# Earlier statistics, a corner corrected ahead of the residual, and a last pair stored in three parts

## What was changed

The chain starts seven groups ahead of its batch instead of five, and the statistics run 15 groups ahead instead of 13. TensorE sums means three groups after the chain's start and spreads five after it (before: two and three), and VectorE's steps are placed later in the chain. A fourth batch gets a special start. GpSimd corrects the corner of each group as soon as its first DCT has been split, ahead of the residual; the residual waits for that, and the store waits for the residual alone. The last group's residual is done in two halves, and the last pair goes out as one half and two quarters.

```diff
-FIRST_CHAINS = (-4, 0, 5)
+FIRST_CHAINS = (-4, 0, 5, 11)
-CHAIN_PLACES = {(0, 2): [0], (1, 1): [1, 2], (1, 2): [3, 4], (2, 1): [5, 6, 7, 8], (3, 1): [9], (3, 2): [10, 11, 12],
-                (4, 0): [13, 14]}
+CHAIN_PLACES = {(0, 2): [0], (2, 1): [1, 2], (2, 2): [3, 4], (4, 1): [5, 6, 7, 8], (5, 2): [9], (6, 0): [10, 11, 12],
+                (6, 2): [13, 14]}
-               5: (15, 17), 6: (17, 18), 7: (18, 20), 8: (20, 22), 9: (22, 23), 10: (23, 24)}
-TOTAL_PLACES = (2, 3)
-ROOT_PLACE = 4
-FIRST_ROOTS = (0, 3, 8)
-CHAIN_AHEAD = 5
+               5: (15, 17), 6: (17, 18), 7: (18, 20), 8: (20, 22), 9: (22, 23), 10: (23, 24), 11: (24, 25), 12: (25, 27),
+               13: (27, 28), 14: (28, 30), 15: (30, 31), 16: (31, 32)}
+TOTAL_PLACES = (3, 5)
+ROOT_PLACE = 6
+FIRST_ROOTS = (0, 3, 8, 14)
+CHAIN_AHEAD = 7
 STATS_AHEAD = CHAIN_AHEAD + BATCH
...
             def store(g):
                 s = slot(g) // PAIR
-                sp.wait_ge(out_done, g // PAIR + 1)
+                sp.wait_ge(added, g + 1)
...
-            for g in range(SINGLE_LOADS - LOAD_AHEAD, groups + RESIDUAL_LAG):
+            for g in range(SINGLE_LOADS - LOAD_AHEAD, groups):
                 step(g)
+            store_part(groups - 2, 0, IMAGES)
+            store_part(groups - 1, 0, IMAGES // 2)
+            store_part(groups - 1, IMAGES // 2, IMAGES // 2)
...
             def residual(g):
...
+                dve.wait_ge(mean_off, g + 1)
+                if g == groups - 1:
+                    dve.wait_ge(y_first_half, 1)
+                    residual_part(g, slice(0, BANK)).then_inc(last_half, 1)
                 dve.wait_ge(y_done, g + 1)
...
             def take_mean_off(g):
-                s, (m, b, i) = slot(g) - 1, place_in_batch(g - 1)
-                corner = x_ring[0:1, s:s + PAIR, 0:COLS:P]
-                shift = dc_shift[0:1, b, i:i + PAIR]
+                s, (m, b, i) = slot(g), place_in_batch(g)
+                corner = x_ring[0:1, s, 0:COLS:P]
+                shift = dc_shift[0:1, b, i:i + 1]
                 pool.wait_ge(chain_done, (m + 1) * CHAIN)
-                pool.wait_ge(added, g + 1)
                 pool.sem_inc(waits_passed)
-                nc.gpsimd.tensor_tensor(corner, corner, shift.unsqueeze(2).broadcast_to([1, PAIR, IMAGES]),
-                                        ALU.add).then_inc(out_done, 1)
-
-            for g in range(groups + MEAN_LAG):
-                if inside(g):
-                    low_of_t(g)
-                if inside(g - MEAN_LAG) and (g - MEAN_LAG) % PAIR == PAIR - 1:
-                    take_mean_off(g - MEAN_LAG)
+                nc.gpsimd.tensor_tensor(corner, corner, shift.broadcast_to([1, IMAGES]),
+                                        ALU.add).then_inc(mean_off, 1)
+
+            for g in range(groups):
+                low_of_t(g)
+                take_mean_off(g)
...
-            for g in range(8, groups + RESIDUAL_LAG):
+            for g in range(8, 13):
+                step(g)
+            stage1(13)
+            total_means(3)
+            stage2(11)
+            total_spreads(3)
+            for g in range(14, groups + RESIDUAL_LAG):
                 step(g)
```

More of the change, by code:

```diff
@@ L44 @@
 RESIDUAL_LAG = 2
-MEAN_LAG = RESIDUAL_LAG + 2
 T_GAIN = 64.0
@@ L147, in build @@
         added = sem("added")
-        out_done = sem("out_done")
+        mean_off = sem("mean_off")
+        y_first_half = sem("y_first_half")
+        last_half = sem("last_half")
         block = ctx.enter_context(nc.Block())
@@ L193, in store, with store_part @@
                 ).then_inc(stored[s], 16)
+            def store_part(g, first, images):
+                s, i = slot(g) // PAIR, g % PAIR * IMAGES + first
+                if first + images < IMAGES:
+                    sp.wait_ge(last_half, 1)
+                else:
+                    sp.wait_ge(added, g + 1)
+                sp.dma_start(
+                    pairs_out[g // PAIR][:, i:i + images, :],
+                    x_ring[:, slot(g), first * P:(first + images) * P].rearrange("p (i w) -> p i w", w=P),
+                ).then_inc(stored[s], 16)
             def step(g):
                 if g % PAIR == PAIR - 1:
-                    if inside(g):
+                    if inside(g) and g != groups - 1:
                         store(g)
@@ L212, in _ @@
                 load_one(g)
-            for g in range(SINGLE_LOADS - LOAD_AHEAD, groups + RESIDUAL_LAG):
+            for g in range(SINGLE_LOADS - LOAD_AHEAD, groups):
                 step(g)
+            store_part(groups - 2, 0, IMAGES)
+            store_part(groups - 1, 0, IMAGES // 2)
+            store_part(groups - 1, IMAGES // 2, IMAGES // 2)
             for s in range(RING // PAIR):
-                sp.wait_ge(stored[s], groups // RING * 16)
+                sp.wait_ge(stored[s], (groups // RING + (2 if s == RING // PAIR - 1 else 0)) * 16)
         @block.vector
@@ L284, in stats_chain @@
                     if batch >= RATES:
-                        dve.wait_ge(out_done, starts[batch - RATES + 1] // PAIR)
+                        dve.wait_ge(mean_off, starts[batch - RATES + 1])
                     last = nc.vector.scalar_tensor_tensor(out=dc_shift[:, b, 0:n], in0=rstd[:, 0:n], scalar=-dc_of_ones * T_GAIN,
@@ L290, in residual, with residual_part @@
             def residual(g):
-                s, (m, b, i) = slot(g), place_in_batch(g)
+                m, _, i = place_in_batch(g)
                 if i == 0:
                     dve.wait_ge(chain_done, (m + 1) * CHAIN)
+                dve.wait_ge(mean_off, g + 1)
+                if g == groups - 1:
+                    dve.wait_ge(y_first_half, 1)
+                    residual_part(g, slice(0, BANK)).then_inc(last_half, 1)
                 dve.wait_ge(y_done, g + 1)
-                nc.vector.scalar_tensor_tensor(out=x_ring[:, s, :], in0=y_ps[g % 2][:, :],
-                                               scalar=undo[:, b, i:i + 1],
-                                               in1=x_ring[:, s, :], op0=ALU.mult, op1=ALU.add).then_inc(added, 1)
+                cols = slice(BANK, COLS) if g == groups - 1 else slice(0, COLS)
+                residual_part(g, cols).then_inc(added, 1)
+            def residual_part(g, cols):
+                s, (_, b, i) = slot(g), place_in_batch(g)
+                return nc.vector.scalar_tensor_tensor(out=x_ring[:, s, cols], in0=y_ps[g % 2][:, cols],
+                                                      scalar=undo[:, b, i:i + 1],
+                                                      in1=x_ring[:, s, cols], op0=ALU.mult, op1=ALU.add)
             def chain_at(g, place):
@@ L416, in stage2 @@
                     last = nc.tensor.matmul(into, low[:, cols], dh[:, :], start=False, stop=True, skip_group_check=True)
+                    if g == groups - 1 and i == IMAGES // 2 - 1:
+                        last.then_inc(y_first_half, 1)
                 last.then_inc(y_done, 1)
```

## What the kernel has to compute

```python
def _gn(v, G=32, eps=1e-5):
    B_, C_, H_, W_ = v.shape
    g = v.reshape(B_, G, C_ // G, H_, W_)
    m = jnp.mean(g, axis=(2, 3, 4), keepdims=True)
    s = jnp.var(g, axis=(2, 3, 4), keepdims=True)
    return ((g - m) / jnp.sqrt(s + eps)).reshape(v.shape)

def _L0_conv_ref(x):                      # Wx, Wy: 128 x 128 DCT matrices
    y = jnp.einsum('bchw,vw->bchv', x, Wx)
    return jnp.einsum('bchv,kh->bckv', y, Wy)

x = x + _L0_conv_ref(_gn(x))
```

## The kernel as it stood

| | |
|---|---|
| runs | 1708.86 us median (1701.4 to 1708.95, 3 runs) |
| profiled execution | 1706.9 us, its span 1705.1 us |
| TensorE busy | 1671.4 us (98%) |
| VectorE, ScalarE, GpSimd busy | 1406.0, 1245.3, 1139.0 us |
| transfers | 537 MB, 317 GB/s on average, DMA engines at 9 tenths or more in all slices but the last |
| TensorE waits for sums of means (L238) | 11.4 us in 10 waits, 5.6 us of it in the first 60 us |
| TensorE's granted clock | 1.00 from 100 to 1680 us |

### One profiled run, no edit

How to read it: one execution, slowest core, us unless ns; L and a number is a source line. 1 busy time by engine, 2 the same in 40 slices (tenths; PEclk the granted TensorE clock), 3 DMA queues, 4 the chain that set the end, 5 groups by cost and what they waited for, 6 DMA issues and landing times.

```text
span 1705.1 us, 50432 instructions
## 1 busy us (share of the span) xinstructions
PE 1671.4 (98%) x20740; PEld 1660.2 (97%) x20740; DVE 1406.0 (82%) x2513; ACT 1245.3 (73%) x2114; POOL 1139.0 (67%) x773
## 2 busy tenths in 40 slices
PE   6999999999999999999999999999999999999996
PEld 6999999999999999999999999999999999999996
DVE  7888888888888888888888888888888888888873
ACT  4677777777777777777777777777777777777774
POOL 3666666666666666666666666666666666666665
PEclk8999999999999999999999999999999999999998
DMA  9999999999999999999999999999999999999997
GB/s 276 315 322 317 327 315 324 314 323 327 323 318 321 319 308 327 324 330 323 322 319 327 315 326 319 315 321 322 317 324 321 321 323 319 323 320 321 314 309 221
DMA packets 667028, 540.20 MB, mean 317 GB/s; under 512 B 8240, under 2 KB 536752, under 8 KB 666800
## 3 DMA queue, kind: packets, MB, share of 16 engines
q1 hardware_dynamic: 666800, 536.97, 105.7%
HBM read 268.50 MB, written 268.44 MB: 315 GB/s over the span
## 4 chain that ended last, share of the span: by engine, by line
PE 87%; DMA 5%; DVE 3%; SPq 1%; ACT 1%; POOL 1%; issue 1%; POOLq 0%; ACTq 0%; DVEq 0%
PE t_ps L399 50%; PE y_ps L415 12%; PE y_ps L413 12%; PE y_ps L416 12%; DMA x_ring<-x_dram 5%; DVE part_stats L227 2%; PE chain_ps L422 2%; SPq L190 1%; POOL tl L370 1%; DVE x_ring L295 1%; ACT t_sb L344 1%; ACT th L344 1%; SPq L205 0%; POOL x_ring L380 0%; SPq L182 0%
## 5 line engine op out<-in xcount | busy, mean ns | idle before, releaser
L370 POOL TENSOR_TENSOR tl<-t_sb,th 128x1024 f16<-128x1024 f32 x512 | 1094.3, 2137 | 553.0 <-ACT t_sb L344 488.1
L399 PE MATMUL t_ps<-dct,x_ring 128*128 128x128 f32 x8192 | 1035.0, 280 | 7.9 <-DMA x_ring<-x_dram 6.1
L344 ACT ACTIVATE th<-t_ps,inverse 128x512 f16<-128x512 f32 x1024 | 703.9, 687 | 421.6 <-PE t_ps L399 420.9
L399 PEld LDWEIGHTS t_ps<-dct,x_ring 128*128 128x128 f32 x8192 | 960.9, 193 | 8.2 <-issue 6.0
L295 DVE SCALAR_TENSOR_TENSOR x_ring<-y_ps,undo,x_ring 128x1024 f32<-128x1024 f32 x512 | 656.4, 1282 | 232.4 <-PE y_ps L416 231.7
L413 PE MATMUL y_ps<-dh,th 128*128 128x128 f16 x4096 | 712.7, 219 | 1.4 <-DVE x_ring L295 1.4
L416 PE MATMUL y_ps<-dh,tl 128*128 128x128 f16 x4096 | 712.8, 219 | 0.0
L415 PE MATMUL y_ps<-dl,th 128*128 128x128 f16 x4096 | 712.8, 219 | 0.0
L344 ACT ACTIVATE t_sb<-t_ps,inverse 128x512 f32<-128x512 f32 x1024 | 705.0, 689 | 0.0
L227 DVE BATCH_NORM_STATS2 part_stats<-x_ring 128x6 f32<-128x512 f32 x1024 | 649.9, 677 | 29.4 <-DMA x_ring<-x_dram 29.2
L415 PEld LDWEIGHTS y_ps<-dl,th 128*128 128x128 f16 x4096 | 400.9, 98 | 5.9
(11 more groups left out here) (20 smaller groups left out, 136.6 us busy)
## 6 DMA issues: line engine op xcount, KB each, us to landing
out_dram<-x_ring SPq DMA_DIRECT2D x256, 1024.0 KB, 9.5
x_ring<-x_dram SPq DMA_DIRECT2D x254, 0.5 KB, 9.7
x_ring<-x_dram SPq DMA_DIRECT2D x4, 512.0 KB, 6.7
dct<-dct_dram SPq DMA_DIRECT2D x1, 64.0 KB, 1.8
```

Source lines behind the costliest of these rows:

```text
L344: last = nc.scalar.activation(into, t, ACT.Identity, scale=inverse[:, b, 1, i:i + 1])
L370: nc.gpsimd.tensor_tensor(tl[:, g % SPLIT_RING, :], t_sb[:, g % T_RING, :], th[:, g % SPLIT_RING, :], ALU.subtract).then_inc(tl_done, 1)
L399: last = nc.tensor.matmul(t_ps[n % T_BANKS][:, i % (BANK // P) * P:(i % (BANK // P) + 1) * P], x_ring[:, s, i * P:(i + 1) * P], dct[:, :], ...
```

## Expected

The prediction took transfers to bind almost as tightly as TensorE. It set 3.3 us lost to later loads against 3 to 4 us won at the end, nothing measurable: 1706 us, range 1695 to 1715.

## Measured

New time over old: 0.9955, so close to no change.

| | before | after |
|---|---|---|
| runs | 1704.63 us median (20 runs) | 1695.13 us median (1690.89 to 1706.39, 20 runs) |
| ratio, 95% interval | | 0.9955 (0.9943 to 0.9966) |
| profiled execution, its span | 1706.9, 1705.1 us | 1694.5, 1692.7 us |
| last matmul starts | 1693.32 us | 1686.05 us |
| from there to the end of the span | 11.8 us | 6.65 us |

The change makes the kernel faster by 0.45%, about 7.7 us; the medians lie 9.5 us apart, inside the interval, which is 5.8 to 9.7 us.

The account below looks back on a forecast made before the run.

Parts of the forecast that it names:

- The likeliest case: Whole kernel: 3.3 us lost against 3 to 4 us won, nothing measurable; 1706 us, within 0.5% given 0.60.
- Stores that wait for the residual alone go out no earlier: SyncE's stores: it runs pairs behind what it may store, so stores freed before the corner go out no sooner.
- The waits for sums of means come back as waits of the statistics: TensorE's 11.4 us of waits are no gain; statistics want loads two groups sooner, putting TensorE about 3.3 us later.
- Nothing else changes in the middle: Before the end: the sum held only the 3.3 us lost, with no further gain or loss.
- The end wins 3 to 4 us: After the last matmul: half a residual and no corner save about 1 us, a smaller last transfer 2 to 3.
- the smaller last transfer: Last store of the run: a quarter of the bytes was estimated to save 2 to 3 us.
- The strongest way to the other side: If SyncE waits for the corner, earlier stores let loads lead; sum waits and tail go, near 1695 us; over 0.5% faster: 0.27.

## Looking back

### Why the prediction was only half right

The likeliest case was 1706 us with nothing that can be measured, a loss of 3.3 us and a gain of 3 to 4 us; measured were 1695.13 us, 0.45% faster than before. The time lies 0.13 us inside the lower edge of the stated range, 1695 to 1715 us, and its sum did not bring it there. The forecast also stood on a median of three runs, 1708.86 us, which is 4.2 us above that of 20.

The main cause is the place at which TensorE asks for the sum of a batch's spreads (the second of its two small sums per batch of eight groups). Before, VectorE's reduction ended 0.06 us ahead of TensorE's weight load for the sum (819.07 and 819.13), and the distance from one batch's sum to the next, its period, was 25.965 us against 25.89 after, 0.075 us longer. Over 63 full batches that is 4.7 us; with the earlier chain alone moved, 3.6 us were measured. Asking five groups into the chain removes it. Asking at four in the changed kernel, which puts the ask as close behind the reduction as before and changes nothing else, took the time to 0.9996 of before, with a period of 26.035 us. The other part is the end, from the last matmul on, which is 5.1 us shorter; it counts because the later ask hides what the corner ahead of the residual costs in pace.

- *Stores that wait for the residual alone go out no earlier.* This held, but for the end: at 900 us SyncE had issued 131 stores after, of 134 that it might have, and 130 before. With only the corner (the one element of each image that GpSimd corrects) put ahead of the residual, the last load went out at 1624.5 us; with the corner behind the residual for all but one pair it went out at 1622.3, on another chip.
- *The waits for sums of means come back as waits of the statistics, and TensorE ends 3.3 us later.* This step failed. VectorE's waits for loads did grow, from 29 to 127 us, but TensorE did not pay: with the chain alone moved, VectorE waited 101 us for loads and the period fell to 25.89 us, the time to 0.998 of before. VectorE idled 232 us ahead of residuals for want of a product before, and 130 us after: the waits for loads took the place of that idle time, 261 us of both before and 257 after, and cost TensorE nothing. In the profiled pair loads were also sooner, the last at 1625.2 us after and 1636.5 before; on the chips of the experiments it went out at 1620.7 with the chain alone and 1622.3 with the old chain, so this is not what the chain brings.
- *Nothing else changes in the middle.* The sum had no term for the spreads at all. The list of waits showed 1.0 us for them, all in the first 60 us, and TensorE's busy row showed no gap; the loss stood in the pace of the batches, in the 266 ns of the spreads' matmul against 242 for the means, and in the idle time ahead of its weight loads. That the loss is VectorE's timing and not the transfers' is shown by the kernel before with half its stores left out, whose period stayed at 25.96 us, and by the ask alone, which brings it back when it is moved to four.
- *The end wins 3 to 4 us, by the corner, half a residual and a smaller last transfer.* The end won 5.1 us, but the parts were wrong. The 2 to 3 us for the smaller last transfer had no row behind them: the three-part store and the split residual together bring 0.55 us (an end of 7.2 us with the pair whole, 6.65 us with both). The rest is that stores no longer stack up: before, the corners of groups 506 and 507 waited in GpSimd's order behind its subtraction for the last group (the remainder of the float16 split), and three stores of 1 MB went out between 1692.2 and 1695.3 us. Letting that one pair's corners go first, on the kernel before, gained 2.4 us of the end and took it to 0.9988 of before.
- *The strongest way to the other side* named the right time, 1695 us, and the wrong mechanism: earlier stores did not let the loads lead.

The corner ahead of the residual has a price that the later ask hides. With it and the old chain the period is 26.03 us instead of 25.965, over 63 batches 4 us, which nearly cancels the 4.6 us that it wins at the end: that kernel took 0.9998 of before. In the trace VectorE's residual then starts 0.07 us behind the first matmul of its step (817.36 and 817.29) where it was 0.01 us before (815.90 and 815.89), and the spreads follow later; that the one more wait ahead of each residual is what delays it is a guess that no run tried by itself.

In the profiled pair 2.4 us more lie in visible waits for sums of means after 1500 us, which the kernel after does not have. On the chips of the experiments the kernel before took 1699 us instead of 1704.6, and with one pair's corners moved it had 0.8 us of waits for sums of means between 60 and 1690 us there, against 5.8 us, and VectorE waited for no load after 100 us. Its last load went out at 1622.3 us there, against 1636.5. Why loads came sooner on those chips stays open. The three-part store was not timed against the whole one on the same chip; its 0.55 us is read from two traces, and the ratios, 0.9952 whole and 0.9955 in parts, do not tell them apart.

### What to carry to other kernels

When an engine is busy without a gap, measure the distance between two marks that recur, here one sum per batch, and compare it with the same work without the suspected wait: here a just-in-time hand-over cost 0.075 us, stood in no list of waits, and was worth some 4 us over 63 batches. Here an earlier ask that made an engine with idle time wait was free, as its idle time took up the waits; look for such idle time before a wait is counted as a loss. At the end, look for stores that are held in another engine's order and go out together.

### What the runs showed of the hardware

In the kernel before, idle time of 0.035 us ahead of a weight load (1.2 us in 34 batches) went with 0.075 us of pace: the two matmuls of the sum behind it took 0.39 us together instead of 0.34. A store of 1 MB that went out 6.4 us after the one before it, with only the corner put ahead, took 5.1 us from issue to landing, and issuing it 0.37 us; in the steady state of the kernel before, between loads, it was 9.5 us and 2.9 us.
